# Row maxima of attention brought to the scores by a transpose, GpSimd and three row copies instead of VectorE, a matmul and one wide copy

## The chip, the cores and the metric

One core of a Trainium2 chip runs the whole program. The metric is the device time of one execution in microseconds (us); less is better. The engines of the core are TensorE (PE in the profile), VectorE (DVE), ScalarE (ACT), GpSimd (POOL) and SyncE (SP), which only issues DMAs here. Each works through its own instructions in program order and waits on semaphores.

## The reference

Four batches of 512 rows, 256 wide, run through six residual steps. The change lies in the second of the six; the first three are one program part, the first layer, which is where the change acts.

```python
x = x + 0.5 * ffn0(layernorm(x))          # linear + top-2 of 8 rank-8 experts
x = x + attn0(layernorm(x))               # the change is in here
x = x + 0.5 * ffn0(layernorm(x))
x = x + 0.5 * moe(layernorm(x))           # 32 experts, 4 per token
x = x + latent_attention(layernorm(x))
x = x + 0.5 * moe(layernorm(x))

# attn0: 16 heads of 16, q, k, v with LoRA
scores = einsum('bhqd,bhkd->bhqk', q, k) * 16 ** -0.5
out = einsum('bhqk,bhkd->bhqd', softmax(scores, axis=-1), v)
```

## The kernel before

**Attention in groups.** `first_layer` handles 4 batches x 16 heads in 16 groups of 4 heads. q and k are each split into three bf16 terms and stacked in 96 rows (NT) of the SBUF tiles QS and KS, so that one bf16 matmul with 96 rows of contraction gives an fp32-like product. For each group there are two passes. `maximum` multiplies with queries on the partitions, and VectorE takes each row's maximum (L759) into the tile mx, one column for each of 4 heads x 4 query tiles. `score` multiplies again with keys on the partitions; ScalarE takes the exponential (L534). The maximum must be subtracted ahead of it, but it belongs to the free dimension there. So it is added as extra contraction rows: KS holds constant rows, QS holds the maxima split in three bf16 terms. Then `values` (L415) multiplies with V, ScalarE copies the result to Osb (L539), PE turns it and VectorE normalises it.

**Slots and points.** The order is written out by hand. `points` runs i from -2 to 5 and p from 0 to 31. Eight points make a slot, g = 4*i + p//8. This text numbers the slots by g, so slot 9 is i=2, p=8 to 15. In slot g PE does the maxima of group g and the scores of group g-2. At every point each engine calls its `side(i, p)`, which holds the work of the other steps: the feed-forward chains of two batches (F1, F2), the q, k, v projections of the next batch, the output projection of the last one. Score and maximum products have two PSUM banks each, so PE stops when ScalarE or VectorE is two instructions behind.

**How the maxima travel before.** At point 0 of slot g+1 VectorE splits the 128x16 tile of group g in three bf16 terms, placed in mterm (`split_maxima`, SPLIT, four instructions of L130 to L133). At point 4 PE turns them with four matmuls on an identity (L326) into 12 rows of psT, and ScalarE copies these 12 rows to QS, repeated for the 4 heads, 12x2048 (L475, MX). KS has 12 pad rows that are -1 for one head each, so that each head meets its own three. PE waits for this at the first score of group g, in slot g+2.

**GpSimd's order.** In each i (four slots) GpSimd runs, strictly in this order: `terms` of the next batch (four times, bf16 splits of q and k, from L805 on), then for q = 0, 1, 2 the indirect row stores `rows` of batch i-2 (4, 6, 6 of them; L138 to rows_dram), the sorting steps `route` (only i = 0), the table stores `entry` (7 or 8; L138 to table_dram; i = 1, 2, 3), and with q = 0 `bias` (L801). `rows` and `entry` end with a wait until all of their stores have landed. SP's queue loads the q and k terms back from HBM (L878), clears rows_dram (L860), and loads the weights of the 32 experts in three pairs of 2 MB, the second half of the terms of batch 3 and the first weight pair when the scores of slot 9 are done (L874, L892), the next pair at the end of slot 13 (L896).

Of the kernel before, what the change touches and what calls it, by code (L numbers as in the profile page):

```python
# [18 lines left out]
P = 128  # L19
# [126 lines left out]
def first_layer(nc, r, ident, ring, wt, wmain, wlora, iota, bias_qk, bias_v, bias_o, part_dram, slot, rows_dram,  # L146
# [15 lines left out]
    NR = 3 * HPG  # L162
    KC = NT + NR
# [4 lines left out]
    TO, NRM, SPLIT, MX = (1, 9, 17, 25), (2, 10, 18, 26), 0, (4, 12, 20, 28)  # L168
# [11 lines left out]
    def turn_units(i, p):  # L180

        g = 4 * i + p // 8
        out = []
        if ffn_at(i, p, 1):
            out += [("x",) + ffn_at(i, p, 1) + (u,) for u in range(2)]
        if ffn_at(i, p, 7):
            out.append(("h",) + ffn_at(i, p, 7))
        if p == QT and 0 <= i + 1 < B:
            out += [("q", i + 1, k) for k in range(KD)]
        if p == AT and 0 <= i - 1 < B:  # L190
            out += [("ao", i - 1, k) for k in range(KD)]
        if p in TO and 0 <= g - 3 < GROUPS:
            out.append(("o", g - 3))
        if p in MX and 0 <= g - 1 < GROUPS:
            out.append(("mx", g - 1))
        return out
# [22 lines left out]
    with ExitStack() as ctx:  # L219
# [14 lines left out]
        def scratch(cols, dt=F32):  # L234
# [26 lines left out]
        mrest, mterm, identb = sb("mrest", [P, 16]), sb("mterm", [P, TPB * NR], BF16), sb("identb", [P, P], BF16)  # L261
        stripes = Pr[0:3, 0:4 * L].bitcast(BF16)[:, 0:7 * L]
# [10 lines left out]
         mterm_ready, striped, pads_in, max_up, hid_ones) = (sem(n) for n in (  # L273
             "fn_ready", "main_read", "h_copied", "gap_ready", "ex_ready", "h_gated", "an_ready", "xd_ready", "o_read",
             "biased", "qf_ready", "part_ready", "mterm_ready", "striped", "pads_in", "max_up", "hid_ones"))
# [27 lines left out]
        def _(pe):  # L303
# [15 lines left out]
            def side(i, p):  # L319
                for key in turn_units(i, p):  # L320
                    kind = key[0]
                    if kind == "mx":
                        pe.wait_ge(mterm_ready, key[1] + 1)
                        pe.wait_ge(t_free, t_index[key])
                        for qt in range(TPB):
                            ins = pe.matmul(psT[NT:KC, qt * P:(qt + 1) * P], mterm[:, qt * NR:(qt + 1) * NR], identb[:, :],  # L326
                                            start=True, stop=True, tile_position=(0, NT))
                        ins.then_inc(t_ready, 1)
# [64 lines left out]
            def score(g, kt, c):  # L393
                n, h, o = 16 * g + 4 * kt + c, (g % 4) * HPG + c, (g // 4 % 2) * SLOT
                if kt == 0 and c == 0:
                    pe.wait_ge(max_up, g + 1)
                    if g == 0:
                        pe.wait_ge(pads_in, 16 * HPG)
# [64 lines left out]
        def _(act):  # L463
            for dst, src in route_loads(idx, upper, number[:, :]):
                act.dma_start(dst, src).then_inc(route_in, 16)
            def side(i, p):
                for key in turn_units(i, p):
# [4 lines left out]
                    if kind == "mx":  # L472
                        g = key[1]
                        o = (g // 4 % 2) * SLOT + (g % 4) * HPG * L
                        act.copy(QS[NT:KC, o:o + HPG * L].rearrange("r (c q) -> r c q", q=L),  # L475
                                 psT[NT:KC, :].unsqueeze(1).to_broadcast([NR, HPG, L])).then_inc(t_free, 1)
                        emptied(act, key)
                        act.sem_inc(max_up, 1)
# [64 lines left out]
        def _(dve):  # L543
# [97 lines left out]
            def terms(c):  # L641
                o = (c % 2) * 3 * L
                dve.wait_ge(qf_ready, c + 1)
                if c >= 2:
                    dve.wait_ge(part_saved[c % 2], 16 * (c // 2))
# [8 lines left out]
            def split_maxima(g):  # L654
                dve.wait_ge(u_free, 16 * (g + 1))
                if g >= 1:
                    turned(dve, ("mx", g - 1))
                q3 = lambda t: t.rearrange("p (c q) -> p c q", q=TPB)
                m3 = mterm[:, :].rearrange("p (q c t) -> p t c q", c=HPG, t=3)
                split3(dve, link, q3(mx[g % 2][:, :]), q3(mrest[:, :]), m3[:, 0], m3[:, 1], m3[:, 2], mterm_ready)  # L660

            def side(i, p):
                g = 4 * i + p // 8
                if p % 8 == SPLIT and live(g - 1):
                    split_maxima(g - 1)
                if p in NRM and live(g - 3):
                    normalise(g - 3)
                if i == -2 and p == F1 + 1:
                    dve.tensor_scalar(wlora[64:65, :], wlora[64:65, :], 0.5, None, ALU.mult)
                    one_hot()  # L670
                    dve.tensor_copy(identb[:, :], ident[:, :])
# [92 lines left out]
        def _(pool):  # L764
            step = Link(pool, pstep, ptick)
            step(pool.memset(stripes, 0.0))
            pool.memset(stripes[:, 3 * L:4 * L], -1.0).then_inc(striped, 1)
# [46 lines left out]

            def rows(b, lo, hi):
# [26 lines left out]
        def _(sp):  # L842
# [6 lines left out]
            sp.wait_ge(striped, 1)  # L849
            n = KS.shape[1] // (HPG * L)  # L850
            for c in range(HPG):
                sp.dma_start(KS[NT + 3 * c:NT + 3 * c + 3, :].rearrange("r (n q) -> r n q", q=HPG * L),
                             stripes[:, (3 - c) * L:(7 - c) * L].unsqueeze(1).to_broadcast([3, n, HPG * L])
                             ).then_inc(pads_in, 16)
# [820 lines left out]
```

## Time and profile before

| | |
|---|---|
| median of 3 runs | 1552.52 us (1549.04 to 1555.19) |
| the profiled execution | 1555.19 us, its span 1553.4 us |
| first layer, until the last row store | 0 to about 546 us |
| busy, share of the span | PE 78%, DVE 60%, ACT 44%, POOL 35% |
| mean granted clock of TensorE | 0.884 of full speed |

A row of a timeline is: start, duration, engine, line, operation, out<-in, shape, count of merged instructions, and in brackets how long the engine sat idle before it and what ended the wait. "L138" and "L130" to "L133" are lines of helpers, so the tile names tell which use is meant; QS and KS lie in the tile "arena". Each engine reaches a slot at its own time, within about 2 us; the slot starts quoted here are VectorE's.

### The profile page before, as it was taken

Reading aid. Unit: us, or ns where it says so; the run is one execution under the profiler, and the core shown is the slowest. Engines: PE = TensorE matmul, PEld = TensorE weight load, DVE = VectorE, ACT = ScalarE, POOL = GpSimd, SP = SyncE. Lnnn points to the kernel's source line nnn. Section 1 sums busy time; section 2 is a strip of 40 time slices with the busy share of each in tenths; the row PEclk is TensorE's granted clock in tenths of the full one; section 3 lists DMA queues with packets and bytes.
Section 4 is the critical chain, followed back from the end, with each engine's and each line's share of the span. In section 5 each row is a group of like instructions: output and inputs, shape, how many; then the busy total and the mean of one; then the engine's idle time right before and its main releaser. Section 6 shows DMA issues by size and latency. Waiting matters only on the chain. (4 is left out here: it accounts for less than half of the span.)

```text
span 1553.4 us, 20958 instructions
## 1 busy us (share of the span) xinstructions
PE 1209.0 (78%) x5960; PEld 750.6 (48%) x5960; DVE 937.0 (60%) x2666; ACT 676.1 (44%) x1706; POOL 548.0 (35%) x558
## 2 busy tenths in 40 slices
PE   4777898888976259998058889979979999299990
PEld 2432343333333138886025556645745656188870
DVE  6777576877762212322938877897797794123227
ACT  2223555565653025555025554555455453155550
POOL 2053251445533315554011211252143133355550
PEclk8786888999987569999569999999999999699995
DMA  4657074381304164544500000010001011444448
GB/s 117 108 82 218 21 104 161 50 208 35 136 26 159 45 228 160 161 157 153 165 0 1 1 1 1 5 38 14 1 21 35 7 69 38 146 153 158 162 137 274
DMA packets 80235, 145.84 MB, mean 94 GB/s; under 512 B 13869, under 2 KB 62062, under 8 KB 77310
## 3 DMA queue, kind: packets, MB, share of 16 engines
q1 hardware_dynamic: 62142, 102.31, 24.1%
q0 software_dynamic: 17408, 42.00, 7.6%
q8 instruction: 55, 0.90, 0.3%
q14 instruction: 54, 0.44, 0.1%
q10 hardware_dynamic: 576, 0.18, 0.0%
HBM read 81.11 MB, written 63.00 MB: 93 GB/s over the span
## 5 line engine op out<-in xcount | busy, mean ns | idle before, releaser
L138 POOL DMA_INDIRECT outs_dram<-m_ys,dest x192 | 184.1, 959 | 176.0 <-ACT m_ys L994 174.2
L1336 ACT ACTIVATE a_pr<-a_psA,a_nb 128x512 f32<-128x512 f32 (+3 forms) x256 | 132.6, 525 | 238.5 <-DVE a_nb L1453 238.0
L1014 DVE TENSOR_TENSOR m_hm<-m_psG,m_sg 128x128 f32<-128x128 f32 x192 | 55.9, 291 | 292.7 <-ACT m_sg L988 292.7
L759 DVE TENSOR_REDUCE a_mx<-a_psU 128x1 f32<-128x512 f32 x256 | 164.3, 683 | 80.0 <-PE a_psU L390 78.7
L1058 PE MATMUL m_psG<-arena,m_xgT 128*128 x768 | 205.3, 391 | 0.5 <-issue 0.2
L1392 POOL TENSOR_TENSOR a_q<-a_q,a_t 64x512 f32<-64x512 f32 x64 | 81.0, 1266 | 342.5 <-DVEq L1448 327.1
L534 ACT ACTIVATE a_P<-a_psS 128x512 f32<-128x512 f32 x256 | 143.0, 597 | 80.3 <-PE a_psS L401 78.1
L138 POOL DMA_INDIRECT rows_dram<-a_xd,slot x128 | 124.9, 976 | 125.1 <-DVE a_xd L124 60.1
L1058 PEld LDWEIGHTS m_psG<-arena,m_xgT 128*128 128x128 f32 x768 | 133.6, 194 | 15.4 <-issue 3.8
L390 PE MATMUL a_psU<-arena 96*128 96x512 bf16 x256 | 105.8, 420 | 39.1 <-DVE a_mx L759 37.5
L1049 PE MATMUL m_psX<-ident,m_xg 128*128 128x128 f32 x384 | 75.1, 279 | 73.8 <-DMA m_xg<-rows_dram 73.8
L1453 DVE TENSOR_REDUCE a_nb<-a_psA 128x1 f32<-128x512 f32 (+3 forms) x256 | 113.4, 484 | 27.0 <-PE a_psA L1248 17.1
L1074 PE MATMUL m_psY<-arena,m_hT 128*128 x384 | 115.2, 383 | 0.0
L982 ACT COPY m_xgT<-m_psX 128x256 f32<-128x256 f32 x192 | 72.5, 378 | 94.3 <-PE m_psX L1049 93.9
L401 PE MATMUL a_psS<-arena 108*128 108x512 bf16 x256 | 103.5, 411 | 10.8 <-ACT a_P L534 10.2
L1463 DVE TENSOR_SCALAR a_pr<-a_pr,a_rec 128x512 f32<-128x512 f32 (+3 forms) x256 | 102.5, 422 | 6.8
L1049 PEld LDWEIGHTS m_psX<-ident,m_xg 128*128 128x128 f32 x384 | 55.0, 144 | 94.7 <-issue 67.4
L1246 PE MATMUL a_psA<-arena,a_q 128*128 128x512 f32 (+3 forms) x256 | 94.8, 481 | 5.7 <-ACT a_pr L1336 5.7
L994 ACT COPY m_ys<-m_psY 128x256 f32<-128x256 f32 x192 | 71.4, 372 | 52.3 <-PE m_psY L1074 52.1
L1246 PE MATMUL a_psA<-a_kT,a_q 128*128 128x512 f32 (+3 forms) x256 | 90.0, 461 | 5.3 <-ACT a_pr L1336 5.2
L988 ACT ACTIVATE m_sg<-m_psG 128x128 f32<-128x128 f32 x192 | 53.3, 277 | 91.7 <-PE m_psG L1058 91.7
L1445 DVE TENSOR_TENSOR a_t<-a_psU,la_sin 32x512 f32<-32x512 f32 x128 | 87.9, 687 | 1.7
(248 smaller groups left out, 2199.9 us busy)
## 6 DMA issues: line engine op xcount, KB each, us to landing
m_xg<-rows_dram SPq DMA_DIRECT2D x48, 512.0 KB, 4.2
arena<-in_mo_w SPq DMA_DIRECT2D x8, 2048.0 KB, 11.1
arena<-part_dram SPq DMA_DIRECT2D x96, 128.0 KB, 6.1
rows_dram<-arena SPq DMA_DIRECT2D x12, 1024.0 KB, 11.9
m_xg<-outs_dram SPq DMA_DIRECT2D x16, 512.0 KB, 4.4
m_ys<-outs_dram SPq DMA_DIRECT2D x16, 512.0 KB, 4.6
part_dram<-a_part SPq DMA_DIRECT2D x16, 384.0 KB, 6.0
outs_dram<-m_ys,dest POOLq DMA_INDIRECT x192, 2.6
```

What stands on the lines that cost most here:

```text
L138: pool.indirect_dma_start(out=rows_dram, out_offset=bass.IndirectOffsetOnAxis(ap=slot[:, c:c + 1], axis=0), in_=row, in_offset=None).then_ ...
L390: pe.matmul(psU[n % 2][:, :], QS[0:NT, o + h * L + qt * P:o + h * L + (qt + 1) * P], KS[0:NT, o + h * L:o + (h + 1) * L], start=True, stop ...
L401: pe.matmul(psS[n % 2][:, :], KS[0:KC, o + h * L + kt * P:o + h * L + (kt + 1) * P], QS[0:KC, o + h * L:o + (h + 1) * L], start=True, stop ...
L534: act.activation(Pr[:, o:o + L], psS[c % 2][:, :], ACT.Exp).then_inc(exp_done, 1)
L759: dve.tensor_reduce(mx[g % 2][:, 4 * kt + qt:4 * kt + qt + 1], psU[n % 2][:, :], AX, ALU.max).then_inc(u_free, 1)
L1049: ins = pe.transpose(psX[m % 2][:, k * P:(k + 1) * P], xg[:, o + k * P:o + (k + 1) * P], ident[:, :])
L1058: ins = pe.matmul(psG[b % 2][:, 0:2 * INTER], xgT[:, (b % 2) * D + k * P:(b % 2) * D + (k + 1) * P], GU[:, ds(e * (KD * 2 * INTER) + k * 2 ...
L1074: pe.matmul(psY[m % 2][:, 0:D], hT[:, (m % 2) * P:(m % 2 + 1) * P], DW[:, ds(e * D, D)], start=True, stop=True).then_inc(y_done, 1)
L1246: pe.matmul(psA[:, AT[t]:AT[t] + (t + 1) * P], qh[:, t * P:(t + 1) * P], kh[:, 0:(t + 1) * P], start=True, stop=False)
L1336: ins = act.activation(pr[S % 2][:, AT[t]:AT[t] + (t + 1) * P], psA[:, AT[t]:AT[t] + (t + 1) * P], ACT.Exp, bias=nb[S % 2][:, t:t + 1], sc ...
L1453: ins = dve.tensor_reduce(nb[s % 2][:, t:t + 1], psA[:, AT[t]:AT[t] + (t + 1) * P], AX, ALU.max, negate=True)
L1463: ins = dve.tensor_scalar(pt, pt, rec[s % 2][:, t:t + 1], None, ALU.mult)
```

## The change

The maxima go another way. At point 0 of slot g+1 PE turns the fp32 tile mx of group g (128x16) into 16 rows of psT; ScalarE copies it negated to nm (16x128); GpSimd splits nm into three bf16 terms in mpart (`maxima`, four instructions of 16x128 each); at point 3 of the same slot ScalarE waits for that split and issues three DMAs, each of which lays 16 pieces of 128 elements end to end in one row of QS (1x2048). PE waits for the three to land at the first score of group g. In `turn_units` the mx entry is now the first of its point; it was the last. VectorE's `split_maxima` is gone with its call. KS keeps three pad rows of ones instead of twelve, written with one DMA instead of four. The score matmuls contract over 99 rows instead of 108.

```diff
-    TO, NRM, SPLIT, MX = (1, 9, 17, 25), (2, 10, 18, 26), 0, (4, 12, 20, 28)
+    MX, TO, NRM, MAXROWS = (0, 8, 16, 24), (1, 9, 17, 25), (2, 10, 18, 26), 3
@@ turn_units
+        if p in MX and 0 <= g - 1 < GROUPS:
+            out.append(("mx", g - 1))
...
@@ tensor, side
-                        pe.wait_ge(mterm_ready, key[1] + 1)
-                        pe.wait_ge(t_free, t_index[key])
-                        for qt in range(TPB):
-                            ins = pe.matmul(psT[NT:KC, qt * P:(qt + 1) * P], mterm[:, qt * NR:(qt + 1) * NR], identb[:, :],
-                                            start=True, stop=True, tile_position=(0, NT))
-                        ins.then_inc(t_ready, 1)
+                        pe.wait_ge(u_free, 16 * (key[1] + 1))
+                        turn(key, [(psT[0:16, 0:P], mx[key[1] % 2][:, :])])
@@ tensor, score
-                    pe.wait_ge(max_up, g + 1)
+                    pe.wait_ge(max_in, 48 * (g + 1))
@@ scalar
+            def max_rows(g):
+                act.wait_ge(mpart_ready, g + 1)
+                o = (g // 4 % 2) * SLOT + (g % 4) * HPG * L
+                for t in range(3):
+                    act.dma_start(QS[NT + t:NT + t + 1, o:o + HPG * L], mpart[:, t * P:(t + 1) * P]).then_inc(max_in, 16)
+
             def side(i, p):
+                g = 4 * i + p // 8
+                if p % 8 == MAXROWS and live(g - 1):
+                    max_rows(g - 1)
...
-                        act.copy(QS[NT:KC, o:o + HPG * L].rearrange("r (c q) -> r c q", q=L),
-                                 psT[NT:KC, :].unsqueeze(1).to_broadcast([NR, HPG, L])).then_inc(t_free, 1)
+                        if key[1] >= 1:
+                            act.wait_ge(mpart_ready, key[1])
+                        act.mul(nm[:, :], psT[0:16, 0:P], -1.0).then_inc(t_free, 1)
                         emptied(act, key)
-                        act.sem_inc(max_up, 1)
+                        act.sem_inc(nm_ready, 1)
@@ vector
             def terms(c):
+                dve.wait_ge(pads_in, 16)
...
-                dve.tensor_copy(identb[:, :], ident[:, :])
...
+                        if g >= 2 and kt == 0 and qt == 0:
+                            turned(dve, ("mx", g - 2))
@@ gpsimd
-            step(pool.memset(stripes, 0.0))
-            pool.memset(stripes[:, 3 * L:4 * L], -1.0).then_inc(striped, 1)
+            pool.memset(part[0:3, 0:L], 1.0).then_inc(ones_set, 1)
...
+            def maxima(g):
+                pool.wait_ge(nm_ready, g + 1)
+                if g >= 1:
+                    pool.wait_ge(max_in, 48 * g)
+                split3(pool, step, nm[:, :], nrest[:, :], mpart[:, 0:P], mpart[:, P:2 * P], mpart[:, 2 * P:3 * P], mpart_ready)
+                pool.wait_ge(mpart_ready, g + 1)
...
             for i in range(-2, B + 2):
                 b = i + 1
+                if live(4 * i - 1):
+                    maxima(4 * i - 1)
                 if 1 <= b < B:
                     for c in range(4):
                         terms(b, c)
                 for q, lo, hi in ((0, 0, 4), (1, 4, 10), (2, 10, 16)):
                     if 0 <= i - 2 < B:
                         rows(i - 2, lo, hi)
+                    if live(4 * i + q):
+                        maxima(4 * i + q)
                     if i == 0:
                         route(q)
```

## Rows read from the trace of the kernel before

**Rows 1.** Groups of instructions by line and shape, first 640 us.

```profile
L475 ACT CAST arena<-a_psT 12x2048 bf16<-12x2048 f32 x16 | 29.7, 1857 | 5.6 <-PE a_psT L326 5.0
L493 ACT COPY a_hid<-a_psW 128x64 f32<-128x64 f32 x32 | 6.8, 212 | 40.1 <-DVE a_topi L554 40.1
L783 POOL TENSOR_TENSOR arena<-arena 128x128 f32<-128x128 f32 x1 | 0.5, 452 | 0.2 <-POOL arena L783 0.2
```

**Rows 2.** Timeline of PE, slot 3: starts of three neighbouring `values`.

```profile
154.19 1.06 PE L415 MATMUL a_psO<-a_P,a_V 128*32 128x512 f32 x8
...
157.50 1.06 PE L415 MATMUL a_psO<-a_P,a_V 128*32 128x512 f32 x8
...
161.45 0.39 PE L401 MATMUL a_psS<-arena 108*128 108x512 bf16 x1 [1.17 <-ACT a_P L534]
...
162.26 1.06 PE L415 MATMUL a_psO<-a_P,a_V 128*32 128x512 f32 x8
```

**Rows 3.** Timeline of VectorE at the start of slot 3, and of PE in slot 4.

```profile
151.40 0.19 DVE L130 CAST a_mterm<-a_mx 128x16 bf16<-128x16 f32 x1
...
152.31 2.60 DVE L759 TENSOR_REDUCE a_mx<-a_psU 128x1 f32<-128x512 f32 x4
...
170.93 0.39 PE L390 MATMUL a_psU<-arena 96*128 96x512 bf16 x1 [2.88 <-DVE a_mx L759]
```

**Rows 4.** Timeline of GpSimd, VectorE and PE in slot 1.

```profile
119.14 4.08 POOL L779 TENSOR_TENSOR arena<-arena 128x2048 f32<-128x2048 f32 x1
...
119.23 4.05 DVE L565 TENSOR_TENSOR a_oh<-iota,a_idxf 128x32 f32<-128x32 f32 x1
...
123.64 2.21 DVE L571 TENSOR_TENSOR a_G<-a_G,a_oh 128x32 f32<-128x32 f32 x1
...
126.37 1.06 PE L311 MATMUL a_psT<-ident,a_hid 128*64 128x128 f32 x4 [7.94 <-DVE a_hid L575]
```

**Rows 5.** Timeline of ScalarE's queue at the start: cost of issuing a DMA.

```profile
1.66 0.45 ACTq L465 DMA_DIRECT2D arena<-in_c_upper  x1
```

**Rows 6.** Timeline of GpSimd, slots 9 to 11.

```profile
307.89 1.01 POOL L138 DMA_INDIRECT rows_dram<-a_xd,slot  x1 [0.28 <-POOL a_part L133]
...
320.15 0.95 POOL L138 DMA_INDIRECT table_dram<-a_number,dest  x1 [7.45 <-DMA rows_dram<-a_xd,slot]
...
327.71 0.96 POOL L138 DMA_INDIRECT table_dram<-a_number,dest  x1 [0.30 <-issue]
339.90 2.77 POOL L801 TENSOR_TENSOR x<-x,bo 128x256 f32<-128x256 f32 x4 [11.23 <-DMA table_dram<-a_number,dest]
...
351.95 0.96 POOL L138 DMA_INDIRECT table_dram<-a_number,dest  x1 [1.71 <-DMA rows_dram<-a_xd,slot]
```

**Rows 7.** Timeline of ScalarE near point 3 of slots 9 and 10.

```profile
312.83 2.37 ACT L534 ACTIVATE a_P<-a_psS 128x512 f32<-128x512 f32 x4 [0.91 <-PE a_psS L401]
...
328.48 0.69 ACT L486 ACTIVATE a_xT<-a_psT,bv 128x512 f32<-128x512 f32 x1
```

**Rows 8.** Timeline of SP's queue, end of slot 9.

```profile
321.39 5.53 SPq L878 DMA_DIRECT2D arena<-part_dram  x12
327.02 0.84 SPq L892 DMA_DIRECT2D arena<-in_mo_w  x2
```

**Rows 9.** Timeline of ScalarE, SP's queue and GpSimd: slots 13 and 14.

```profile
391.88 0.95 POOL L138 DMA_INDIRECT table_dram<-a_number,dest  x1 [2.38 <-DMA rows_dram<-a_xd,slot]
...
393.88 2.37 ACT L534 ACTIVATE a_P<-a_psS 128x512 f32<-128x512 f32 x4 [0.91 <-PE a_psS L401]
...
404.01 0.80 SPq L896 DMA_DIRECT2D arena<-in_mo_w  x2
...
410.91 0.69 ACT L486 ACTIVATE a_xT<-a_psT,bv 128x512 f32<-128x512 f32 x1
...
418.77 0.95 POOL L138 DMA_INDIRECT table_dram<-a_number,dest  x1 [6.76 <-DMA rows_dram<-a_xd,slot]
```

**Rows 10.** Tile psT: least, median and largest time in ns of one transpose.

```profile
L311 PE MATMUL a_psT<-ident,a_hid x32: 272/300/423, 25.5 to 512.9; 128*64 128x128 f32 x32
```

More of the change, by code:

```diff
@@ L161, in first_layer @@
     NT = len(Q_PART) * HD
-    NR = 3 * HPG
-    KC = NT + NR
+    KC = NT + 3
     SLOT = H * L
@@ L193, in turn_units @@
             out.append(("o", g - 3))
-        if p in MX and 0 <= g - 1 < GROUPS:
-            out.append(("mx", g - 1))
         return out
@@ L260, in first_layer @@
         mx = [sb(f"mx{i}", [P, 16]) for i in range(2)]
-        mrest, mterm, identb = sb("mrest", [P, 16]), sb("mterm", [P, TPB * NR], BF16), sb("identb", [P, P], BF16)
-        stripes = Pr[0:3, 0:4 * L].bitcast(BF16)[:, 0:7 * L]
+        nm, nrest, mpart = sb("nm", [16, P]), sb("nrest", [16, P]), sb("mpart", [16, 3 * P], BF16)
         Osb, AO, rec = sb("Osb", [P, L]), sb("AO", [P, TPB * D]), sb("rec", [P, 16])
@@ L272, in first_layer @@
         (fn_ready, main_read, h_copied, gap_ready, ex_ready, h_gated, an_ready, xd_ready, o_read, biased, qf_ready, part_ready,
-         mterm_ready, striped, pads_in, max_up, hid_ones) = (sem(n) for n in (
+         nm_ready, mpart_ready, ones_set, pads_in, max_in, hid_ones) = (sem(n) for n in (
              "fn_ready", "main_read", "h_copied", "gap_ready", "ex_ready", "h_gated", "an_ready", "xd_ready", "o_read",
-             "biased", "qf_ready", "part_ready", "mterm_ready", "striped", "pads_in", "max_up", "hid_ones"))
+             "biased", "qf_ready", "part_ready", "nm_ready", "mpart_ready", "ones_set", "pads_in", "max_in", "hid_ones"))
         part_saved, terms_in = ([sem(f"{n}{i}") for i in range(2)] for n in ("part_saved", "terms_in"))
@@ L395, in score @@
                 if kt == 0 and c == 0:
-                    pe.wait_ge(max_up, g + 1)
+                    pe.wait_ge(max_in, 48 * (g + 1))
                     if g == 0:
-                        pe.wait_ge(pads_in, 16 * HPG)
+                        pe.wait_ge(pads_in, 16)
                 if n >= 2:
@@ L472, in side @@
                     if kind == "mx":
-                        g = key[1]
-                        o = (g // 4 % 2) * SLOT + (g % 4) * HPG * L
-                        act.copy(QS[NT:KC, o:o + HPG * L].rearrange("r (c q) -> r c q", q=L),
-                                 psT[NT:KC, :].unsqueeze(1).to_broadcast([NR, HPG, L])).then_inc(t_free, 1)
+                        if key[1] >= 1:
+                            act.wait_ge(mpart_ready, key[1])
+                        act.mul(nm[:, :], psT[0:16, 0:P], -1.0).then_inc(t_free, 1)
                         emptied(act, key)
-                        act.sem_inc(max_up, 1)
+                        act.sem_inc(nm_ready, 1)
                     elif kind == "x":
@@ L652, in add @@
                 return dve.tensor_tensor(xj, bank(key)[:, :], xj, ALU.add).then_inc(free_of(key), 1)
[L654 to L660, printed above, removed]
             def side(i, p):
                 g = 4 * i + p // 8
-                if p % 8 == SPLIT and live(g - 1):
-                    split_maxima(g - 1)
                 if p in NRM and live(g - 3):
@@ L848, in _ @@
             sp.dma_start(table_dram.rearrange("(p n) o -> p (n o)", p=P), spare).then_inc(table_clear, 16)
[L849 to L854, printed above, removed]
+            sp.wait_ge(ones_set, 1)
+            n = KS.shape[1] // L
+            sp.dma_start(KS[NT:KC, :].rearrange("p (n q) -> p n q", q=L),
+                         part[0:3, 0:L].unsqueeze(1).to_broadcast([3, n, L])).then_inc(pads_in, 16)
             def clear(lo, hi):
```

## The prediction

> **What bounds the kernel now.** I read the busy shares first (no engine is above 78%, so the limit differs by stage), then the chain that ended last (it reaches back only into the second expert stage, and says nothing of the part that changes), then the groups of instructions of the first 640 us, and then the timelines of all engines slot by slot, since the order is written by hand. The reader is to see three things. First, the first layer is one coupled pipeline: the products of a slot can run no further ahead than two PSUM banks, so any hold on PE, VectorE or ScalarE of more than about 2 us delays all three, and everything after attention 3 (the serial feed-forward of the last batch, the row stores, the expert stage) starts that much later. A microsecond won or lost in slots 1 to 16 is one of the total. Second, the maxima cost little where they are: VectorE's four split instructions take 0.91 us of a slot [rows 3], ScalarE's copy 1.86 us [rows 1]. Third, GpSimd is idle much of the time, but not when it matters: in slots 9, 10, 13 and 14 it works through stores in a fixed order and then sits waiting for them to land [rows 6, 9]. The change puts work that is due at a set point behind that.
>
> **What it takes away.** (a) VectorE's split: 16 x 0.91 = 14.6 us of VectorE. It counts where PE waits for a maximum behind a long VectorE chain at a slot's start, as for 2.88 us in slot 4 [rows 3]. PE has such waits of over a microsecond near the start of seven slots (2, 4, 7, 8, 11, 12, 15), so 7 x 0.91 = 6.4 us gained; bounds 0 and 14.6.
> (b) ScalarE's copy. In slot 3 `values` come at 154.19, 157.50 and 162.26: a pair of points takes 3.31 us, and 4.76 with the copy and the four small matmuls in it, so they cost 1.45 there [rows 2]. In their place come one copy of 16x128, as dear as a 128x64 copy or a little more, 0.21 to 0.28 [rows 1], and three DMA issues of 0.45, 1.4 us in all [rows 5]. 1.4 us in one piece holds PE about half as long as 1.86 us. I take 0.7 gained in five slots, 3.5 us (slots with much PE work hide either one); bounds 0 and 9.
> (c) Slot 1. GpSimd's sorting steps slow VectorE: a 128x32 VectorE instruction took 4.05 us, as long as the GpSimd one beside it (4.08), another took 2.21, where a small VectorE instruction undisturbed takes 0.19 [rows 3]; PE waited 7.94 us for that chain [rows 4]. The Trainium skill has this as a rule: GpSimd shares its SBUF interfaces with VectorE and contends with instructions of two SBUF inputs ("GPSIMD Engine Reference", section Key points); the trace agrees, and the sum goes by the rows alone. Now `maxima(1)` stands ahead of the second sorting step and waits for slot 2, so that step leaves slot 1 and falls beside one-input maxima: 4.05 + 2.21 - 2 x 0.19 = 5.9 us saved, of which I keep 5, since `bias` slides into part of the gap. Bounds 0 and 7.94. The first clears of rows_dram wait for the third sorting step and move with it, by about a slot; their first user, the row stores, comes at 307.89 [rows 6].
> (d) Little things. The four L326 matmuls and one fp32 transpose cost PE about the same; 99 instead of 108 rows of contraction change no column count, so nothing; the start's memsets and pad DMAs lie ahead of everything. The mx turn now stands at points 0 and 8, ahead of the x and h turns, which need psT back from ScalarE: at five places PE waits for one copy, 0.4 us each, loss 2 us (at most the 1.17 of [rows 2] each, 6).
> Sum of the small parts: -6.4 - 3.5 - 5 + 2 = **-12.9 us**; bounds -25 and +6.
>
> **What it adds: GpSimd's split is late three times.** One split is two two-input and two one-input instructions of 16x128; a 128x128 one takes 0.45 [rows 1], with 0.18 between: at most 2.3, I take 2.0 us. ScalarE waits for it at point 3, and behind ScalarE stand its exponentials, so PE and then VectorE.
> *Slots 1 to 8.* GpSimd reaches each split before ScalarE's point 3: even after the `terms` of a batch it is free within 5 us of the slot's start. No hold.
> *Slot 9.* GpSimd has the `terms` and four row stores ahead of it; the stores land only at 319.9, 7.45 us after issue, because 12 term loads are in flight [rows 6]. Split done 321.9, three issues, 323.3. ScalarE is at point 3 after the second of the four exponentials of 312.83, at 313.9 [rows 7]. It is held 9.4 us; less the lead of about 1.4 that PE has, and the 1.45 of the copy that is gone, the pipeline loses 6.5.
> *Slot 10.* Seven table stores go from 322.2 (in before from 320.15, the last at 327.71) to 330.7. Then they must land. In before that took 11.2 us under SP's loads [rows 6]; those loads, which follow the scores of slot 9, now start at 321.39 + 6.5 = 327.9 and the weights at 333.5 [rows 8]. I take 9.5: 340.2. `bias` and six row stores take 339.90 to 350.24 in before [rows 6], so until 350.5; landing 4 us, between the quiet 1.7 and the loaded 7.45: 354.7 with the next dispatch. Split 356.8, issues 358.2. ScalarE reaches point 3 at 328.5 + 6.5 = 335.0 [rows 7]: **held 23.2 us**, all of it lost, since PE waits for the very next ScalarE copy. Bounds: 13 (landings of 2 and 1.7) and 28 (11.2 and 7.45).
> *Slots 11 to 13.* The pipeline is now 29.7 us late, GpSimd's next stores (351.95 before, 357.1 now) only 5, so it has 24 us in hand and waits for the pipeline again. In slot 13 it is tight: first row stores landed at 391.6 + 29.7, split 423.3; ScalarE's point 3 at 395 + 29.7 = 424.7 [rows 9]. Spare: 1.4 us.
> *Slot 14.* GpSimd is 31.7 us behind its old time; its six row stores are out at 412.0 + 31.7 = 443.7. They landed at 418.5 in before, 14.5 us after the weight loads of 404.01 began [rows 9]; those now begin at 433.7, so 448.2, split and issues 451.6. ScalarE's point 3: 410.9 + 29.7 = 440.6. **Held 11.2 us**; bounds 8 and 15.
> *Slots 15 and 16.* Again in hand. Holds: 6.5 + 23.2 + 11.2 = **40.9 us**.
> *The clock.* A PE that has waited runs slower for a while (a transpose took 272 ns at best, 423 at worst [rows 10]; the one after the 7.94 us wait was among the slow). Three new gaps: I add 3 us; bounds 0 and 8.
>
> **Sum.** 1553.4 - 12.9 + 40.9 + 3 = 1584.4 us of span. The profiled execution lies 1.8 above its span and 2.7 above the median, so the median goes from 1552.5 by the same 31.0 to **1583.5 us**.
>
> **Rivals.** (1) Stores land sooner. The table stores of slot 10 go out mostly before the loads now and may land in 2 us; the hold is 13 instead of 23: about 1571 us. For it: they are issued from 322.2, the loads from 327.9. Against: the last two are issued into the loads, and the weights follow at once. (2) More slots miss. Slot 13 has 1.4 us to spare, and the row copies themselves need time to land: they leave at point 3 and are due five points later, about 8 us at 3.31 a pair [rows 2]. Stores issued into the loads took 7.45 us [rows 6]. If copies of ScalarE's queue take 10, PE is held again at the start of slots 4, 10 and 11, 2 to 4 us each, and slot 13 loses some 3: about 1595 us. The Trainium skill says that DMAs from different engines' queues run on the same 16 DMA engines and interleave ("DMA: Bandwidth & Descriptors", section Issuing engines are not separate DMA queues), so a queue of its own would not save these copies; no ScalarE DMA of before ran beside such loads. (3) The other side: the holds stay below 12.9 us in all, and the relief of VectorE wins. It takes GpSimd being at `maxima(9)` before about 341 instead of 354.7; nothing in the order allows that unless both landings shrink to almost nothing and slot 9's too: then the time is 1553.4 - 12.9 + 0 to 10, a median of about 1545. (4) It moves nothing: the holds just pay for the relief, 1552.
>
> **How the numbers follow.** Chances: forecast 0.58, (1) 0.2, (2) 0.13, (3) 0.06, (4) 0.03. The range, 1562 to 1602, holds the forecast with its bounds, (1) and (2); it leaves out (3), (4) and the extreme sums. A change of 0.5%, 7.8 us, is about what a measurement of this kernel can tell. Faster by more than that 0.06, within it 0.05, slower 0.89.
>
> **What would show it.** In the changed profile ScalarE's (or its queue's) longest waits should be for GpSimd's a_mpart, three of them of about 9, 23 and 11 us, at about 314, 335 and 440 us less what slots 1 to 8 gained; GpSimd should have no wait for nm in slots 9, 10, 13, 14; slot 1 should be about 5 us shorter, the 4.05 us instruction gone; the first layer should end about 31 us later and the expert stages be unchanged. Wrong would be: waits of PE at a slot's first score for the row copies, a hold in slot 13, or no hold in slot 10.

## The result and the profile after

The changed kernel is slower: 1597.90 us, the median of 4 runs (1587.52 to 1598.66), against 1551.72 for the kernel before (4 runs, 1549.04 to 1555.19). The ratio is 1.028, with an interval of 1.023 to 1.033. The forecast was 1583.5, in a range of 1562 to 1602. The profiled execution of the changed kernel took 1589.9 us, its span 1588.1, 34.7 more than the span before.

The page's row of busy times shows no engine that became the bound: all but GpSimd have a smaller share than before.

```profile
PE 1216.4 (77%) x5912; PEld 749.3 (47%) x5912; DVE 916.4 (58%) x2601; ACT 648.9 (41%) x1706; POOL 568.9 (36%) x621
```

To find the place I took ScalarE's copy of a group's output to Osb as a clock face. From slot 3 on it stands once in each slot, so the distance between two copies is the length of a slot as ScalarE lives it (its boundaries differ from VectorE's by some 2 us). Only three slots grew much:

| stretch between copies | before | after | longer by |
|---|---|---|---|
| start to the copy of slot 9 | 307.2 | 299.6 | -7.6 |
| slot 9 | 16.5 | 24.4 | +7.9 |
| slot 10 | 18.8 | 44.2 | +25.4 |
| slots 11 to 13 | 63.6 | 64.8 | +1.1 |
| slot 14 | 18.8 | 32.5 | +13.7 |
| slots 15 to 17 | 56.5 | 51.2 | -5.3 |
| last copy at | 481.4 | 516.8 | +35.3 |

What follows kept its length: the first load of the expert stage went from 550.12 to 581.37, by 31.3, and from there to the end it is 1003.3 us before and 1006.7 after. In a second profile of the changed kernel that tail is 998.3, so 3 us in it mean nothing.

ScalarE in slots 9, 10 and 14, after the change: in each, the three row-copy issues come late, and the instruction behind them has the long idle time in brackets. The tile `a_mpart` is what they wait for.

```profile
306.11 0.60 ACT L536 ACTIVATE a_P<-a_psS 128x512 f32<-128x512 f32 x1 [0.22 <-PE a_psS L395]
...
312.88 1.81 ACTq L464 DMA_DIRECT2D arena<-a_mpart  x3
314.80 1.08 ACT L536 ACTIVATE a_P<-a_psS 128x512 f32<-128x512 f32 x2 [8.09 <-issue]
...
348.76 1.79 ACTq L464 DMA_DIRECT2D arena<-a_mpart  x3
350.60 0.69 ACT L488 ACTIVATE a_xT<-a_psT,bv 128x512 f32<-128x512 f32 x1 [21.48 <-issue]
...
446.11 1.79 ACTq L464 DMA_DIRECT2D arena<-a_mpart  x3
447.95 0.69 ACT L488 ACTIVATE a_xT<-a_psT,bv 128x512 f32<-128x512 f32 x1 [9.44 <-issue]
```

Held were 8.1, 21.5 and 9.4 us, 39.0 in all. PE's timeline has the same three holes a moment later, with ScalarE's instruction as the releaser:

```profile
315.45 0.61 PE L395 MATMUL a_psS<-arena 99*128 99x512 bf16 x1 [6.98 <-ACT a_P L536]
...
351.34 1.12 PE L309 MATMUL a_psT<-ident,a_AO 128*128 128x128 f32 x4 [22.46 <-ACT a_xT L488]
...
448.69 1.11 PE L309 MATMUL a_psT<-ident,a_AO 128*128 128x128 f32 x4 [10.56 <-ACT a_xT L488]
```

GpSimd's timeline says why the split was late, and answers [rows 6]. In slot 9 the split waits 5.76 us for row stores to land. In slot 10 seven table stores (first and last shown) and six row stores (first and last) go out, with `bias` between:

```profile
304.19 0.96 POOL L138 DMA_INDIRECT rows_dram<-a_xd,slot  x1 [0.30 <-issue]
310.92 0.28 POOL L130 CAST a_mpart<-a_nm 16x128 bf16<-16x128 f32 x1 [5.76 <-DMA rows_dram<-a_xd,slot]
...
313.12 1.01 POOL L138 DMA_INDIRECT table_dram<-a_number,dest  x1 [0.28 <-POOL a_mpart L133]
...
320.77 0.96 POOL L138 DMA_INDIRECT table_dram<-a_number,dest  x1 [0.30 <-issue]
323.27 2.79 POOL L794 TENSOR_TENSOR x<-x,bo 128x256 f32<-128x256 f32 x4 [1.54 <-DMA table_dram<-a_number,dest]
326.33 0.99 POOL L138 DMA_INDIRECT rows_dram<-a_xd,slot  x1 [0.28 <-POOL x L794]
...
332.70 0.96 POOL L138 DMA_INDIRECT rows_dram<-a_xd,slot  x1 [0.31 <-issue]
346.80 0.28 POOL L130 CAST a_mpart<-a_nm 16x128 bf16<-16x128 f32 x1 [13.13 <-DMA rows_dram<-a_xd,slot]
...
444.15 0.28 POOL L130 CAST a_mpart<-a_nm 16x128 bf16<-16x128 f32 x1 [4.61 <-DMA rows_dram<-a_xd,slot]
```

The table stores landed in 1.54 us, where before they took 11.23 [rows 6]; the row stores behind them took 13.13. SP's queue shows what they met: its 12 loads and the weights ([rows 8] before, at the same time to within half a microsecond) now go out behind the table stores and on top of the row stores.

```profile
321.84 5.53 SPq L880 DMA_DIRECT2D arena<-part_dram  x12
327.48 0.86 SPq L894 DMA_DIRECT2D arena<-in_mo_w  x2
```

Last, the stretches of the three slots, before and then after. Columns: stretch, its length, busy time of PE, weight load, DVE, ACT and POOL with counts, granted clock, DMA share, GB/s.

```profile
307.19:323.70 16.51, 14.86 (x81) 5.39 (x82) 12.27 (x25) 11.75 (x20) 7.18 (x8) 1.00 0.83 149
323.70:342.48 18.78, 17.30 (x96) 7.70 (x94) 12.56 (x25) 12.41 (x20) 6.41 (x8) 1.00 1.10 252
406.12:424.91 18.79, 17.31 (x96) 7.70 (x94) 12.57 (x25) 12.42 (x20) 9.45 (x10) 1.00 0.63 252
```

```profile
299.63:324.07 24.44, 17.18 (x79) 5.58 (x79) 11.06 (x18) 10.15 (x19) 13.30 (x18) 0.79 0.50 94
324.07:368.23 44.16, 20.13 (x97) 8.38 (x95) 14.18 (x31) 11.14 (x21) 21.74 (x26) 0.73 0.61 161
433.01:465.53 32.52, 21.19 (x97) 8.92 (x95) 13.61 (x29) 11.14 (x21) 18.95 (x23) 0.78 0.39 151
```

Before, PE was granted full speed in all three; after, 0.79, 0.73 and 0.78. Much the same matmuls kept it busy for 58.5 us instead of 49.5. That is 9.0 us, about what the holds leave over: the three slots lost 47.0 us, ScalarE was held 39.0, the difference is 8.0.

### The profile page after: what moved, and what is told of

Its sections match the earlier page's. It is cut to its first block and busy times, and to the rows that moved or that the text cites. A ratio compares the mean times of both kernels' runs of the same rounds, so it can differ in the third digit from the quotient of the medians.

```text
span 1588.1 us, 20981 instructions
## 1 busy us (share of the span) xinstructions
PE 1216.4 (77%) x5912; PEld 749.3 (47%) x5912; DVE 916.4 (58%) x2601; ACT 648.9 (41%) x1706; POOL 568.9 (36%) x621
## 5 line engine op out<-in xcount | busy, mean ns | idle before, releaser
L1060 PEld LDWEIGHTS m_psG<-arena,m_xgT 128*128 128x128 f32 x768 | 134.1, 195 | 16.9 <-issue 4.5
L384 PE MATMUL a_psU<-arena 96*128 96x512 bf16 x256 | 108.2, 430 | 35.3 <-DVE a_mx L753 33.8
L395 PE MATMUL a_psS<-arena 99*128 99x512 bf16 x256 | 105.4, 417 | 12.5 <-ACT a_P L536 10.8
```

What stands on the lines that cost most here:

```text
L384: pe.matmul(psU[n % 2][:, :], QS[0:NT, o + h * L + qt * P:o + h * L + (qt + 1) * P], KS[0:NT, o + h * L:o + (h + 1) * L], start=True, stop ...
L395: pe.matmul(psS[n % 2][:, :], KS[0:KC, o + h * L + kt * P:o + h * L + (kt + 1) * P], QS[0:KC, o + h * L:o + (h + 1) * L], start=True, stop ...
L1060: ins = pe.matmul(psG[b % 2][:, 0:2 * INTER], xgT[:, (b % 2) * D + k * P:(b % 2) * D + (k + 1) * P], GU[:, ds(e * (KD * 2 * INTER) + k * 2 ...
```

## The experiments

My theory was that of the prediction: nothing is wrong with GpSimd's two microseconds of splitting, it is what stands ahead of them in three slots, and above all the waits for stores to land. Rivals: the new path itself is slow (ScalarE's issues, the copies' landing, the mx turn ahead of the others); or the loss is the clock's. Unless said, the medians and ratios stand against runs of the kernel before on the same chip (medians 1552.7 to 1554.0). "Slots 9/10/14" are lengths between Osb copies; before they are 16.5/18.8/18.8, after 24.4/44.2/32.5. Holes and slots are read in one profiled execution of each kernel. The loss of 46 us is the result's; beside the kernel before on the chip of experiments 1 to 4 the changed kernel is 38 us over, so a share of the loss is given for both.

**1. repeat.** The changed kernel once more, no edit.

> The changed kernel once more, for what its runs differ by: its profiled execution took 1589.9 us, three of its four timed runs 1597 to 1599, one 1587.5. Main theory: the holds of ScalarE behind GpSimd depend on when stores land under SP's loads, and one of the three holds is about 10 us longer in the slower runs. Rival: the clock of TensorE is granted differently after the holds and the holds are the same. If the profile falls in the slower kind, one of the three issue points of the row copies (slots 9, 10, 14) is some 10 us later by the first theory, none by the rival.

Measured: 1591.75 us (1579.72 to 1598.12, 6 runs), ratio 1.025 (1.023 to 1.028); slots 24.0/42.0/35.7. The holes are in the same three slots: 8.0 and 21.3 us in slots 9 and 10, nearly as before, and 15.3 instead of 9.4 in slot 14:

```profile
442.63 0.69 ACT L488 ACTIVATE a_xT<-a_psT,bv 128x512 f32<-128x512 f32 x1 [15.32 <-issue]
```

There SP's weight loads began at 419.90 instead of 429.42, beside the last of the table stores, and GpSimd waited 6.34 us for those to land, where it had waited 1.23 before. The profiled execution was the shortest of all (span 1577.9) with the longest holds, 44.6 us in all, so the main theory, that a longer hold makes an execution slow, has no support; an execution of the slow kind was not profiled. By slot 9 it had gained 14.5 us instead of 7.6. Slot 5, which holds none of the three holes, shows where such a difference comes from; the changed kernel first, then its repeat:

```profile
187.49:216.53 29.04, 25.10 (x115) 11.64 (x115) 17.39 (x48) 12.75 (x28) 14.55 (x19) 0.88 0.59 85
```

```profile
186.97:212.79 25.82, 22.31 (x115) 10.95 (x115) 17.81 (x48) 12.63 (x27) 14.50 (x19) 1.00 0.59 94
```

The same program with the same 115 matmuls, at 0.88 and at 1.00 of the clock: 3.2 us of one slot. Slot 13 differs as much, 16.9 and 13.4. So a difference of 3 us between two single profiles in one slot says nothing of a kernel, unless both had the same clock there; the three holes and the medians do.

**2. before_holds.** The kernel before, with the holes alone: ScalarE waits at point 3 of slots 9, 10 and 14 for the stores that the changed GpSimd waits for. No maxima move.

```diff
             def side(i, p):
+                hold = {(2, 11): (0, 4), (2, 19): (0, 10), (3, 19): (1, 10)}.get((i, p))
+                if hold:
+                    act.wait_ge(placed[hold[0]], 16 * hold[1])
```

> The kernel before with three waits of ScalarE added at point 3 of slots 9, 10 and 14, for the row stores that GpSimd has ahead of the split in the changed kernel (4, 10 and 10 stores landed); nothing else is changed. Main theory: ScalarE is held about 5, 18 and 10 us and all of it reaches the end: 1552 plus 28 to 36, about 1583. Rival (the pipeline makes good such holds, or the cost lies elsewhere): under 1565.

Measured: 1588.43 us (1583.15 to 1593.33, 4 runs), ratio 1.023 (1.019 to 1.027); slots 21.0/38.6/28.5, last copy 513.25. ScalarE now waits for the stores directly:

```profile
316.29 1.09 ACT L537 ACTIVATE a_P<-a_psS 128x512 f32<-128x512 f32 x2 [3.93 <-DMA rows_dram<-a_xd,slot]
...
349.72 0.69 ACT L489 ACTIVATE a_xT<-a_psT,bv 128x512 f32<-128x512 f32 x1 [18.16 <-DMA rows_dram<-a_xd,slot]
...
440.34 0.69 ACT L489 ACTIVATE a_xT<-a_psT,bv 128x512 f32<-128x512 f32 x1 [7.32 <-DMA rows_dram<-a_xd,slot]
```

Three waits of 29.4 us in all, and not one instruction of the new path, give 34 us by the medians, where the changed kernel on this chip has 38. The three slots lost 34.1 us, again more than the waits, and again at a lower granted clock in them (0.92, 0.73 and 0.82): PE was busy 5.3 us longer there, and the waits leave 4.7. The holds are shown to be sufficient for most of the loss.

**3. dve_split.** The changed kernel, with the split on VectorE at point 2 instead of on GpSimd; ScalarE still issues the row copies at point 3.

```diff
+            def maxima(g):                     # now in the VectorE program
+                dve.wait_ge(nm_ready, g + 1)
+                if g >= 1:
+                    dve.wait_ge(max_in, 48 * g)
+                split3(dve, link, nm[:, :], nrest[:, :], mpart[:, 0:P], mpart[:, P:2 * P], mpart[:, 2 * P:3 * P], mpart_ready)
             def side(i, p):
                 g = 4 * i + p // 8
+                if p % 8 == 2 and live(g - 1):
+                    maxima(g - 1)
```

> The changed kernel, but VectorE makes the split of the 16x128 tile at point 2 of the slot, GpSimd makes none; the transpose, the negated copy and the three row copies stay. Main theory: all three holds go, 47 us; VectorE is loaded again with about 0.9 us a slot, and the second sorting step is back in slot 1, so 1550 to 1558 us, near the kernel before. Rival (the row copies are the cost): 1580 or more, with PE waiting for the copies at the slots' first scores.

Measured: 1564.91 us (1560.03 to 1572.65, 6 runs), ratio 1.008 (1.005 to 1.011); slots 16.0/21.7/21.6. All three holds are gone, and with them 27 of the 38 us of the repeat, or 35 of the 46. The rest, 11 us over before, is the path itself with the split back on VectorE; I had expected 6 at most. In the profile it was already 6.9 behind before at the copy of slot 9, 4.5 of it in slot 8 alone, where PE was granted 0.86 instead of 1.00. Slots 10 and 14 are each 2.9 longer than before:

```profile
330.09:351.76 21.67, 19.16 (x94) 8.18 (x92) 13.12 (x27) 10.91 (x20) 9.84 (x13) 0.92 1.08 273
416.75:438.40 21.65, 19.12 (x94) 7.85 (x92) 13.44 (x27) 11.12 (x21) 10.81 (x13) 0.92 0.53 211
```

There ScalarE issues its three DMAs, 1.8 us, ahead of the copy that PE needs next, and PE is granted 0.92 instead of 1.00: its busy time grows by 1.9 us. Which of the two is the larger part this run does not say. Where ScalarE issues nothing and VectorE splits nothing, slot 14 is back at 18.7 and full clock (experiments 8 and 9).

**4. pool_first.** In each quarter of GpSimd's order, the split goes ahead of the row stores.

```diff
-                    if 0 <= i - 2 < B:
-                        rows(i - 2, lo, hi)
                     if live(4 * i + q):
                         maxima(4 * i + q)
+                    if 0 <= i - 2 < B:
+                        rows(i - 2, lo, hi)
```

> The changed kernel with GpSimd's split of a group ahead of the row stores of the same stretch, not behind them. Main theory (the split is late because it stands behind stores and their landing): the hold of slot 9 goes (8 us), since nothing but the terms is ahead of it; that of slot 10 shrinks to what the seven table stores, their landing and bias leave, nearly nothing if they land within 2 us (25 to about 0), that of slot 14 goes too: about 1545 us, the relief of VectorE now showing. Rival (the row copies' DMAs or the turn through three engines are what costs): within 5 us of the changed kernel, about 1590.

Measured: 1575.11 us (1573.33 to 1577.88, 4 runs), ratio 1.015 (1.011 to 1.018); slots 15.1/37.4/32.3. I had expected about 1545 and was wrong. The hold of slot 9 is gone, those of slots 10 and 14 are 16.7 and 11.9 us. Slot 9, without a hold, is 1.4 us shorter than before. Slot 9 of dve_split, where the ScalarE copy is gone too but VectorE splits, stands between the two; dve_split first, then pool_first, both at full clock:

```profile
314.09:330.09 16.00, 14.58 (x79) 5.05 (x79) 11.59 (x22) 10.06 (x19) 7.83 (x9) 1.00 0.73 143
```

```profile
302.46:317.52 15.06, 14.71 (x79) 5.21 (x79) 10.68 (x18) 10.00 (x19) 8.94 (x13) 1.00 0.75 151
```

So of the 1.4 us some 0.5 go with the ScalarE copy and the matmuls, and 0.9 with VectorE's split. In slot 10 the seven table stores and `bias` still stand ahead of the split, and now the table stores are the ones that meet the loads:

```profile
331.64 2.76 POOL L794 TENSOR_TENSOR x<-x,bo 128x256 f32<-128x256 f32 x4 [9.74 <-DMA table_dram<-a_number,dest]
334.46 0.28 POOL L130 CAST a_mpart<-a_nm 16x128 bf16<-16x128 f32 x1
```

The landing wait moved from one store to another: here 9.74 for the table stores and then 1.71 for the row stores, in the changed kernel 1.54 and then 13.13.

**5. no_land_wait.** In the changed order, GpSimd no longer waits for row and table stores to land; one wait for all of them is kept at the end.

```diff
-                pool.wait_ge(entered, 16 * hi)
-                if b < B - 1 or hi == TPB * TOPK:
+                if b == B - 1 and hi == TPB * TOPK:
                     pool.wait_ge(placed[b % 2], 16 * (b // 2 * TPB * TOPK + hi))
+                    pool.wait_ge(entered, 16 * NC)
```

> The changed kernel, but GpSimd doesn't wait for its row and table stores to land before it goes on; the users of the data wait for them instead. Its order is the same. If the landings are what makes the split late (5.8 us in slot 9, 13.1 in slot 10, 4.6 in slot 14 in the changed profile, and the loads they stand behind), all holds shrink below 2 us: about 1592 - 47 = 1545 us, below the kernel before, since the relief of VectorE and of slot 1 is left. Rival (the number of stores ahead of the split is enough to be late, or GpSimd is then held inside the stores by a full queue): slot 10 is still held, 1560 to 1575.

Measured: 1561.97 us (1552.30 to 1566.82, 10 runs), ratio 1.003 (1.000 to 1.006); slots 16.5/29.5/28.6. The rival came, not the 1545 of the main theory: the holds of slots 10 and 14 shrink and stay. What is left is GpSimd's own work, ahead of the split and with no landing wait in it (first and last of six row stores):

```profile
313.06 2.77 POOL L793 TENSOR_TENSOR x<-x,bo 128x256 f32<-128x256 f32 x4
316.11 0.98 POOL L138 DMA_INDIRECT rows_dram<-a_xd,slot  x1 [0.28 <-POOL x L793]
...
322.45 0.96 POOL L138 DMA_INDIRECT rows_dram<-a_xd,slot  x1 [0.30 <-issue]
323.41 0.28 POOL L130 CAST a_mpart<-a_nm 16x128 bf16<-16x128 f32 x1
```

An indirect store costs GpSimd 1.27 us, start to start. Thirteen of them and `bias` are some 19 us, as much as the slot, and ScalarE is still held 9.0 us, its three issues included, without any landing. This kernel is 8 us over before, so the landing waits make some 38 of the 46 us, or 30 of the 38.

**6. late_rows.** `MAXROWS` 3 becomes 6: ScalarE waits and issues at point 6.

> The changed kernel with ScalarE's row copies at point 6 of the slot in place of point 3. Main theory (the point at which ScalarE asks is what turns lateness into a hold): slot 9 and slot 14 without a hold, slot 10 held some 9 us in place of 22 to 25, so 25 to 32 us less than the changed kernel, 1560 to 1567. Rival: the copies now land after PE asks for them at the next slot's first score; PE waits 1 us or more in each of 16 slots and the gain is half of that, 1575 or more.

Measured: 1561.06 us (1553.16 to 1570.30, 10 runs), ratio 1.005 (1.002 to 1.007); slots 22.2/28.2/25.1. Three points more take the holds of slots 9, 10 and 14 from 39.0 to 17.0 us (3.2, 7.9 and 5.9); I had expected none in slots 9 and 14. In their place PE waits for the row copies to land:

```profile
PE a_psS L395 <- DMA arena<-a_mpart: 29.2, 8, 6.9
```

**7. pool_dma.** GpSimd issues the three row copies right after its split, and ScalarE neither waits nor issues.

```diff
                 pool.wait_ge(mpart_ready, g + 1)
+                o = (g // 4 % 2) * SLOT + (g % 4) * HPG * L
+                for t in range(3):
+                    pool.dma_start(QS[NT + t:NT + t + 1, o:o + HPG * L], mpart[:, t * P:(t + 1) * P]).then_inc(max_in, 16)
...
-                if p % 8 == MAXROWS and live(g - 1):
-                    max_rows(g - 1)
```

> The changed kernel, but GpSimd itself issues the three row copies right behind its split, and ScalarE neither waits nor issues. Main theory: ScalarE is never held; PE is held instead where the copies are not there at a slot's first score, some 18 us at the start of slot 11 and 7 at that of slot 15, nothing in slot 9 or 10; ScalarE is rid of 1.8 us of issuing a slot. About 1566 us. Rival (what counts is the wait for GpSimd as such, wherever it stands): 1585 to 1595.

Measured: 1558.10 us (1556.68 to 1562.40, 10 runs), ratio 1.003 (1.001 to 1.005); slots 21.8/30.8/26.7. GpSimd is as late as it was; but now only PE waits, and only at the first score:

```profile
PE a_psS L395 <- DMA arena<-a_mpart: 21.5, 4, 9.3
```

So most of the loss was not that the maxima came late, but that ScalarE, with its exponentials behind it, stood still for them three points into the slot. The 4 us over before are a balance, though: the three slots are still 25.1 us longer than before, not 47.0, and the other slots, with nothing to issue on ScalarE, are 25.3 shorter, not 11.7. Lateness still costs here; experiment 9 shows how much.

The same copies land as soon from either queue when SP's loads are over: PE goes on 1.1 us after the last issue in slot 10 here, and 1.2 us after it in slot 10 of late_rows, where ScalarE issues. That is what the Trainium skill says: DMAs begun by different engines run on the same 16 DMA engines and interleave, and another issuing engine saves only its sequencer's time ("DMA: Bandwidth & Descriptors", section Issuing engines are not separate DMA queues). These two slots agree, and so does slot 9 of late_rows, where the 12 loads of SP's queue began beside the copies and PE could go on only 4.3 us after ScalarE's last issue.

**8 and 9. pool_dma_no_wait, pool_dma_first.** The first is 7 and 5 together. The second also puts the split ahead of the row stores, as in 4.

> GpSimd issues the row copies, and doesn't wait for its stores to land; its order is that of the changed kernel. Main theory: GpSimd's split of slot 10 is done near 325 us as in the run without landing waits, 10 us before PE's slot 11, so the waits of PE for the copies (21.5 us in the run with the landing waits) shrink below 5, and the relief of VectorE is left: 1558 - 17 = about 1541 us, under the kernel before. Rival: the stores queued on the way hold the copies back, since both go out by the same queue; PE still waits 5 to 9 us at slots 11 and 15, 1550.

> The same with the split and the row copies ahead of the row stores. Main theory: no wait of PE for the copies at all; another 2 to 4 us less than with the stores ahead, 1538 us. Rival: no difference, 1541, the waits being gone already.

Measured: 1547.43 us (1541.50 to 1556.50, 12 runs), ratio 0.998 (0.996 to 1.000), slots 15.1/29.4/18.7; and 1538.35 us (1531.67 to 1545.35, 6 runs), ratio 0.992 (0.989 to 0.995), slots 15.1/19.9/18.7. In the first I had expected 1541 and less than 5 us of waits for the copies. PE has one left, at the end of slot 10, and it is 9.2 us:

```profile
332.78 1.56 POOL L813 DMA_DIRECT2D arena<-a_mpart  x3 [0.29 <-POOL a_mpart L133]
```

```profile
342.85 0.61 PE L395 MATMUL a_psS<-arena 99*128 99x512 bf16 x1 [9.15 <-DMA arena<-a_mpart]
```

The last of these copies was issued 8.5 us before PE could go on. They landed late, with 13 stores ahead of them on GpSimd's queue and SP's weight loads in flight; which of the two held them is open.

In the second PE has a wait of 1.2 us left, and the copies of slot 10 land 7.8 us after their last issue. That kernel is faster than both: 0.8% under before, and 53 and 60 us under the two medians of the change as made. It is 14 us under before where pool_dma is 4 over, so the landing waits and the late splits cost pool_dma some 19 us. Its three slots:

```profile
292.49:307.56 15.07, 14.58 (x79) 5.13 (x79) 10.68 (x18) 10.17 (x19) 11.10 (x16) 1.00 0.91 164
307.56:327.47 19.91, 17.30 (x95) 7.66 (x94) 13.51 (x28) 10.70 (x20) 15.87 (x22) 1.00 1.11 258
388.86:407.57 18.71, 17.29 (x94) 7.60 (x92) 12.31 (x23) 10.79 (x20) 14.76 (x22) 1.00 0.59 238
```

Compare its first row with slot 9 of the changed kernel: 79 matmuls with no hold keep the full clock and 14.58 us of PE. What the landing waits are worth in the kernel before, without the rest, was not run, so the 0.8% is that of all the edits together.

**10 and 11. before_route, before_route5.** The kernel before with one wait more, which moves GpSimd's second sorting step out of slot 1, as the change does. The second run is the same kernel again.

```diff
                 elif part == 1:
+                    pool.wait_ge(u_free, 32)
```

> The kernel before with one wait more: GpSimd starts its second sorting step only when the maxima of group 1 are done (start of slot 2), as the changed kernel makes it. My step for slot 1 says that this alone takes 5 us off slot 1 (the 4.05 us VectorE instruction beside the sorting step goes), so 1549 against 1554, with slot 2 no longer. Rival: slot 2 pays it back, no difference.

> The kernel before with the second sorting step held back to slot 2, once more with more rounds: 4 to 5 us under the kernel before (ratio 0.997), as measured; if the first result was chance, a ratio of 1.000 within 0.001.

Measured: 1549.57 us (1542.95 to 1557.81, 10 runs), ratio 0.997 (0.995 to 0.999), and 1549.76 us (1545.77 to 1556.19, 12 runs), ratio 0.999 (0.997 to 1.001). The stretched instructions of [rows 4] are short again, and PE's wait behind them is 2.05 us instead of 7.94:

```profile
119.11 0.18 DVE L565 TENSOR_TENSOR a_oh<-iota,a_idxf 128x32 f32<-128x32 f32 x1
...
119.66 0.19 DVE L571 TENSOR_TENSOR a_G<-a_G,a_oh 128x32 f32<-128x32 f32 x1
```

```profile
120.36 1.06 PE L311 MATMUL a_psT<-ident,a_hid 128*64 128x128 f32 x4 [2.05 <-DVE a_hid L575]
```

The chain thus gives back the 5.9 us of the forecast, but not all of it lasts: PE's waits for maxima up to slot 3 grow from 5.8 to 8.7 us, and the copy of slot 3 comes 1.8 and 1.1 us earlier than before. By the ratios the gain is 1.7 to 4.5 us, at the edge of what can be measured; the interval of the second includes no gain at all.

## Why the prediction was right, and where its terms were not

**The mechanism** was right: three holds of ScalarE, in slots 9, 10 and 14 and in no other, for GpSimd's split behind stores. before_holds shows that they are enough for most of the loss, dve_split that without them 11 us of 38 to 46 stay. Slot 13, with 1.4 us forecast to spare, had 1.4: the split was done at 419.06, ScalarE asked at 420.51.

**The size of the holds.** Forecast 9.4, 23.2 and 11.2 us of ScalarE standing (the last comes to 11.0 by its own terms), measured 8.1, 21.5 and 9.4, in the repeat 8.0, 21.3 and 15.3. In slot 10 that is two wrong terms that cancel. I took 9.5 us for the table stores' landing and 4 for the row stores'; they took 1.54 and 13.13. Rival (1) had the first half right, and its hold of 13 did not come since the 12 loads fell on the next stores instead. The loads were paid for once, by whichever stores were waited for at the time: 11.23 and then 1.71 before [rows 6], 1.54 and 13.13 in the changed kernel, 9.74 and 1.71 in pool_first. Both together are 12.9, 14.7 and 11.5, and 10.1 to 14.5 in the other runs that wait; I had forecast 13.5. The sum was steadier than either of its parts. That it came out so near is luck in the parts.

**From hold to loss.** I took 2.9 off for slot 9 (PE's lead and the copy that is gone), giving 6.5, and put the clock at 3 us for all. Slot 9 lost 7.9, and the three slots together 8.0 more than the holds. The clock is the mis-sized term, past even its upper bound of 8: with PE's granted clock at 0.73 to 0.79 where it was 1.00, PE was busy 9.0 us longer in them. I had looked at single transposes [rows 10], and not at what a whole slot costs at the lower clock; the stretches of before shown above have these slots at 1.00, so they had it to lose. Holds with clock: forecast 43.9, measured 47.0.

**The small parts.** Forecast -12.9 together, with bounds of -25 and +6 (the lower bounds of its terms add to -31.5). At the last copy, 35.3 - 47.0 = -11.7, and -17.3 in the repeat; they did come, but over the whole stretch these profiles can't divide them, since clock differences of 3 us a slot lie on top. Single slots at full clock can: (a) VectorE's relief, forecast 0.91 in seven slots, is 0.4, 0.9 and 0.9 us in slots 3, 9 and 13 (dve_split against pool_first), slots that the forecast didn't count, and is not measured in the seven; (b) what the ScalarE copy and the matmuls leave, forecast 0.7 in five slots, is 0.5 in slot 9 (dve_split, 16.0 against 16.5) and 0.5 in slot 3. But where PE needs ScalarE at point 3, the three issues, 1.8 us and not 1.4, stand in the way: with the holds taken out, slots 10 and 14 were still 2.9 longer (dve_split), which I had put down as a gain. (c) was forecast as 5 and is 1.7 to 4.5 (before_route): the 5.9 of the chain came, and some 3 of it were lost again ahead of slot 3. In the changed kernel PE's wait in slot 1 went only from 7.94 [rows 4] to 5.3, as GpSimd's `terms` step now falls beside other VectorE instructions:

```profile
115.81 3.65 POOL L770 TENSOR_TENSOR arena<-arena 128x2048 f32<-128x2048 f32 x1 [0.18 <-POOL arena L769]
...
117.22 2.26 DVE L561 TENSOR_SCALAR a_den<-a_ex 128x4 f32<-128x4 f32 x1
...
121.01 0.76 DVE L567 TENSOR_TENSOR a_oh<-iota,a_idxf 128x32 f32<-128x32 f32 x1
```

(d) the mx turn ahead of the others: forecast 2, and PE's waits for nm are 4.9 us in seven places, not all of them lost.

```profile
PE a_psT L309 <- ACT a_nm L478: 4.9, 7, 1.3
```

**Rival (2)** did not come as the changed kernel stands: slot 13 holds, PE has no long wait for the row copies. It came in late_rows and pool_dma, as soon as the copies left later; its price for a copy beside such loads, up to 10 us, was near the 7.8 and 8.5 of pool_dma_first and pool_dma_no_wait.

**The median.** Span +34.7 in the profiled execution, against +31.0 forecast; the median moved 46. The three longest of the timed runs, 1597.3 to 1598.7 us, have a mean granted clock of 0.866 to 0.872, the profiled one 0.875, and the shortest of the repeat, 1579.7 us, 0.877. The repeat's median, 1591.75, is 38 us over before. The slower executions thus go with a lower clock, but none of them was profiled; why the changed kernel scatters over 19 us (both sets of its runs) and the kernel before, beside the repeat, over 12 stays open.

## What to carry to other kernels

Before work is moved to an idle engine, read what that engine is doing at the moment when the work is due: the cost of these 2 us was the queue ahead of them, above all waits for stores to land, which nobody had needed promptly until then. Put the wait on the engine that alone needs the result: with the same late maxima the kernel was 38 to 46 us over before with ScalarE waiting and issuing, and 4 over with GpSimd issuing and only PE waiting for the landed rows. Then take the lateness itself away: that kernel was 14 under. And when a pipeline at full clock is given holes, count the slots behind each hole at the lower clock, not the hole alone.

## What the runs showed of the hardware

- In slot 10 the landing of the indirect stores went by what else was in flight: GpSimd waited 1.54 us where the loads were issued only behind the stores (changed kernel) and 1.71 where they were over (before), 9.74 (pool_first), 11.23 (before) and 13.13 (changed kernel) where SP's loads and weights were in flight with them. Three row copies of 4 KB landed 1.1 to 1.2 us after the last issue in quiet, 4.3 beside SP's loads (ScalarE's queue), 8.5 behind 13 stores beside them (GpSimd's queue).
- Waiting cost PE, which ran at full clock before, twice: with holes of 7 to 22 us, the granted clock of the slot fell from 1.00 to between 0.73 and 0.79, and its 79 to 97 matmuls took 2.3 to 3.9 us longer. In one slot without such a hole two executions of one program differed as well, 0.88 and 1.00, 3.2 us.
- Three DMA issues on ScalarE's queue held it for 1.79 to 1.81 us in slots 9, 10 and 14, and for 3.29 in slot 3 of late_rows, while SP issued six DMAs of 1 MB; on GpSimd's queue mostly for 1.56. An indirect one takes GpSimd 1.27.
- A VectorE instruction of 128x4 elements with one tensor input took 2.26 us beside GpSimd's 128x2048 one; the median of its eight executions in the changed kernel is 0.17. The Trainium skill tells of contention for VectorE instructions with two SBUF inputs or in a 2-port performance mode ("GPSIMD Engine Reference", section Key points); the stretched 128x32 instructions, short in before_route, agree, and for this one no run here shows whether it has such a mode.
